# Maxima and scores of causal attention as 32-partition products from packed rows

## The edit

Each batch's high and low parts are now written to DRAM in the projection phase, laid out per head: 32 rows for a head, as four slots of 8. For queries these are high, high, low, low, and for keys high, low, high, ones in the first row. One slot's rows of 128 come back as one load each of `q_pack` and `k_pack`, three slots ahead. The maxima are products over the first 24 rows of a head's 32 partitions, and the scores over all 32; the last slot of `q_pack` gets the negated maxima in its first row. `q_own`, `k_own` and the 16-bit copies are gone. Two products of the same head in one bank share one mask product of 256 columns; where a bank takes two different heads, TensorE waits for its own first mask product before it starts the second head. The attention phase begins once all stores have landed.

```diff
 # projection phase, on the sync engine
+            def store(packs, b, slot, rows):
+                place = packs[128 * G * b:128 * G * (b + 1), :].rearrange("(h s d) n -> h s d n", s=SLOTS_K, d=DK)
+                sp.dma_start(place[:, slot, :, :], rows).then_inc(packed, 16)
+
+            for b in range(NB):
+                cols = slice(b * L, (b + 1) * L)
+                sp.wait_ge(hi_done, 2 * b + 2)
+                store(io["q_packs"], b, 0, q_hi[:, cols])
+                store(io["q_packs"], b, 1, q_hi[:, cols])
+                store(io["k_packs"], b, 0, k_hi[:, cols])
+                store(io["k_packs"], b, 2, k_hi[:, cols])
+                sp.wait_ge(lo_done, b + 1)
+                store(io["q_packs"], b, 2, q_lo[:, cols])
+                store(io["q_packs"], b, 3, q_lo[:, cols])
+                store(io["k_packs"], b, 1, k_lo[:, cols])
+                if b == 0:
+                    sp.wait_ge(unit_rows_done, 1)
+                store(io["k_packs"], b, 3, unit_rows[:])
+            sp.wait_ge(packed, 16 * 8 * NB)
...
 # projection phase, GpSimd and ScalarE
-            with pool.Fori(0, NB) as b:
-                pool.wait_ge(hi_done, b * 2 + 1)
-                nc.gpsimd.tensor_copy(q_bf[:, bass.ds(b * L, L)], q_hi[:, bass.ds(b * L, L)])
...
-                act.wait_ge(hi_done, 2 * b + 2)
-                nc.scalar.activation(k_bf[:, cols], k_hi[:, cols], ACT.Copy)
...
 # attention phase, on the sync engine
-                for slot, piece in ((1, k_hi), (2, k_lo), (3, k_hi)):
-                    sp.dma_start(k_pack[S_ROW * slot:S_ROW * (slot + 1), par, :], piece[src, cols]).then_inc(k_in[par], 16)
-                for slot, piece in ((1, q_hi), (2, q_hi), (3, q_lo)):
-                    sp.dma_start(q_pack[S_ROW * slot:S_ROW * (slot + 1), par, :].bitcast(F32), piece[src, cols])\
-                        .then_inc(q_in[par], 16)
+                rows = bass.ds(u * 128, 128)
+                sp.dma_start(k_pack[:, g, :].bitcast(F32), io["k_packs"][rows, :]).then_inc(k_in[g], 16)
+                sp.dma_start(q_pack[:, g, :].bitcast(F32), io["q_packs"][rows, :]).then_inc(q_in[g], 16)
...
 # VectorE
-            def own_head(b, g, j):
-                rows = slice(S_ROW * g, S_ROW * (g + 1))
-                nc.vector.tensor_scalar(q_own[rows, g, j, :], q_bf[rows, bass.ds(b * L, L)],
-                                        head_mask[rows, j:j + 1], None, ALU.mult).then_inc(q_own_done, 1)
...
 # TensorE, maxima
-                for j, i, c in FILLS[f]:
-                    nc.tensor.matmul(bank[:, c:c + 128 * (i + 1)], q_own[:, gv, j, i * 128:(i + 1) * 128],
-                                     k_bf[:, bass.ds(bv * L, 128 * (i + 1))], start=True, stop=False)
-                    last = nc.tensor.matmul(bank[:, c + 128 * i:c + 128 * (i + 1)], ident_bf[:], above[:],
+
+                def products(j, i, c, opens=True):
+                    rows = slice(S_ROW * j, S_ROW * j + MAX_ROW)
+                    nc.tensor.matmul(bank[:, c:c + 128 * (i + 1)], q_pack[rows, gv, i * 128:(i + 1) * 128],
+                                     k_pack[rows, gv, 0:128 * (i + 1)], start=opens, stop=False)
+
+                def hide_later(c, n):
+                    return nc.tensor.matmul(bank[:, c:c + 128 * n], ident_bf[:], above[:, 0:n, :].rearrange("p a n -> p (a n)"),
                                             start=False, stop=True)
+
+                parts = FILLS[f]
+                if len(parts) == 2 and parts[0][0] == parts[1][0]:
+                    for at, (j, i, c) in enumerate(parts):
+                        products(j, i, c, at == 0)
+                    last = hide_later(parts[1][2] - 128, 2)
+                else:
+                    for at, (j, i, c) in enumerate(parts):
+                        if at:
+                            last.then_inc(head_done, 1)
+                            pe.wait_ge(head_done, v * 2 + (f + 1) * 2 // NF)
+                        products(j, i, c)
+                        last = hide_later(c + 128 * i, 1)
                 last.then_inc(fill_done, 1)
...
 # TensorE, scores
-                    last = nc.tensor.matmul(ab_ps[:, at:at + n], k_own[:, par, j, kt * 128:(kt + 1) * 128],
-                                            q_pack[:, par, L - n:L], start=True, stop=True)
+                    last = nc.tensor.matmul(ab_ps[:, at:at + n], k_pack[head, g, kt * 128:(kt + 1) * 128],
+                                            q_pack[head, g, L - n:L], start=True, stop=True)
...
-                last = nc.tensor.matmul(c_ps[:, 256 * (j % 2):256 * (j % 2) + 256], k_own[:, par, j, 256:384],
-                                        q_pack[:, par, 256:512], start=True, stop=True)
                 if j % 2:
-                    last.then_inc(c_done, 1)
+                    pe.wait_ge(c_half, pair + 1)
+                last = nc.tensor.matmul(c_ps[:, 256 * (j % 2):256 * (j % 2) + 256], k_pack[head, g, 256:384],
+                                        q_pack[head, g, 256:512], start=True, stop=True)
+                last.then_inc(c_done if j % 2 else c_half, 1)
...
 # ScalarE and GpSimd
-                for j in (2, 3):
-                    nc.scalar.activation(k_own[:, g % 2, j, :], k_pack[:, g % 2, :], ACT.Copy,
-                                         scale=head_mask[:, j:j + 1]).then_inc(own_act, 1)
...
-                for j in (0, 1):
-                    nc.gpsimd.tensor_tensor(k_own[:, g % 2, j, :], k_pack[:, g % 2, :],
-                                            head_mask[:, j:j + 1].broadcast_to([128, L]), ALU.mult).then_inc(own_pool, 1)
```

More of the change, by code:

```diff
@@ L33 @@
 S_ROW = HG * DK
+SLOTS_K = S_ROW // DK
+MAX_ROW = (SLOTS_K - 1) * DK
 CONSTS, CONST_COLS = {}, 0
@@ L71, in qkv_phase @@
         q_hi, q_lo, k_hi, k_lo = (keep[n] for n in ("q_hi", "q_lo", "k_hi", "k_lo"))
-        q_bf, k_bf, v_all = keep["q_bf"], keep["k_bf"], keep["v_all"]
+        v_all = keep["v_all"]
         x = sb("x", [128, NT, D])
@@ L92, in qkv_phase @@
         hi_done, lo_done = sem("hi_done"), sem("lo_done")
-        set_in, zeroed = sem("set_in"), sem("zeroed")
-        one_rows = sb("one_rows", [128, 1])
+        zeroed = sem("zeroed")
+        first_row, unit_rows = sb("first_row", [128, 1]), sb("unit_rows", [128, L])
+        first_row_done, unit_rows_done, packed = sem("first_row_done"), sem("unit_rows_done"), sem("packed")
         block = ctx.enter_context(nc.Block())
@@ L100, in _ @@
             v_aug = keep["v_aug"]
[L101 to L104, removed]
             for part, value in ((slice(0, DK), 0.0), (slice(DK, 2 * DK), 1.0), (slice(2 * DK, 32), 0.0)):
                 nc.gpsimd.memset(v_aug[:, :, :, :, part].rearrange("p a t j d -> p (a t j) d"), value)
-            nc.gpsimd.memset(keep["k_pack"][:], 0.0).then_inc(zeroed, 1)
-            pool.wait_ge(set_in, 32)
+            nc.gpsimd.memset(unit_rows[:], 0.0).then_inc(zeroed, 1)
             pool.wait_ge(zeroed, 1)
-            nc.gpsimd.tensor_scalar(keep["k_pack"][:].rearrange("p a n -> p (a n)"),
-                                    keep["k_pack"][:].rearrange("p a n -> p (a n)"), one_rows[:], None, ALU.add)
-            with pool.Fori(0, NB) as b:
-                pool.wait_ge(hi_done, b * 2 + 1)
-                nc.gpsimd.tensor_copy(q_bf[:, bass.ds(b * L, L)], q_hi[:, bass.ds(b * L, L)])
+            pool.wait_ge(first_row_done, 1)
+            nc.gpsimd.tensor_scalar(unit_rows[:], unit_rows[:], first_row[:], None, ALU.add).then_inc(unit_rows_done, 1)
         @block.sync
@@ L229, in _ @@
             dve.wait_ge(w_in, 48)
+            nc.vector.reduce_sum(first_row[:], ident[:, 0:128:DK], AX.X).then_inc(first_row_done, 1)
             inverse_root(1)
@@ L299 @@
 SLOT_ORDER = "s0 t s1 f2 w0 f2 w1 f1 w2 w3 f2 s2 f1 s3 f2".split()
-OWN_AT = (0, 2, 5, 8)
 def attention_phase(nc, io, keep):
@@ L312, in attention_phase @@
         pb = lambda n, w: ctx.enter_context(nc.psum_tensor("b_" + n, [128, w], F32))
[L313 to L316, removed]
+        v_all, ident = keep["v_all"], keep["ident"]
+        q_pack, k_pack, v_aug = keep["q_pack"], keep["k_pack"], keep["v_aug"]
+        sums, den = io["sums"], keep["den"]
         den_in, den_done, recip_out = sem("den_in"), sem("den_done"), sem("recip_out")
-        k_own = sb("k_own", [128, 2, HG, L], F32R)
         probs = sb("probs", [128, 2, 2, PAIR])
@@ L323, in attention_phase @@
         above_f = sb("above_f", [128, 128])
-        ident_bf, above = sb("ident_bf", [128, 128], BF16), sb("above", [128, 128], BF16)
+        ident_bf, above = sb("ident_bf", [128, 128], BF16), sb("above", [128, 2, 128], BF16)
         ab_ps, c_ps, o_ps = pb("ab_ps", 2048), pb("c_ps", 512), pb("o_ps", 512)
@@ L328, in attention_phase @@
         const_in, const_cast, waited = sem("const_in"), sem("const_cast"), sem("waited")
-        k_in = [sem(f"k_in{i}") for i in range(2)]
-        q_in = [sem(f"q_in{i}") for i in range(2)]
+        k_in = [sem(f"k_in{g}") for g in range(G)]
```

(87 more changed lines are left out.)

## What the kernel has to compute

```python
h = _layernorm(x) * (1 + ca) + sa
q, k, v = jnp.split(h @ W_qkv + b_qkv, 3, axis=-1)      # each to (8, 16, 512, 8)
scores = jnp.einsum('bhqd,bhkd->bhqk', q, k) / np.sqrt(DK)
scores = jnp.where(causal[None, None], scores, -jnp.inf)
attn = jax.nn.softmax(scores, axis=-1)
out = jnp.einsum('bhqk,bhkd->bhqd', attn, v)
x = x + ga * (out.transpose(0, 2, 1, 3).reshape(Bx, Lx, Dx) @ W_out + b_out)
# then a mixture of 8 experts, two per token, on 4096 tokens; the change does not touch it
```

## Baseline

| | |
|---|---|
| median of 3 runs (lowest, highest) | 770.46 us (769.4, 773.23) |
| profiled execution, its time and its span | 772.35 us, 770.6 us |
| TensorE products, busy share of the span | 80% |
| TensorE weight loads | 58% |
| VectorE, ScalarE, GpSimd | 74%, 55%, 52% |
| mean granted TensorE clock | 0.89 |
| DMA in all | 55.94 MB, mean 73 GB/s |

### Profiler output for the unedited kernel

One profiled execution on the slowest core, in us unless ns is written; L12 is line 12 of the kernel. 1 busy time (PEld: TensorE's weight loads), 2 busy tenths in 40 slices (PEclk: granted clock), 3 DMA queues, 4 the chain that ended last, 5 costly groups with the idle time before them and its releaser, 6 DMA issues. The chain is left out here.

```text
span 770.6 us, 15723 instructions
## 1 busy us (share of the span) xinstructions
PE 612.9 (80%) x4488; PEld 444.1 (58%) x4489; DVE 573.2 (74%) x1283; ACT 426.2 (55%) x765; POOL 404.0 (52%) x592
## 2 busy tenths in 40 slices
PE   3778899999999999999965444048999999999910
PEld 2444555555555555555554433037888888888810
DVE  5967888888888888888517997984666666666687
ACT  2653677777777777777821233124555555555532
POOL 5120455555555555555627544356666666666435
PEclk9985999999999999999987555578999999999965
DMA  5010122222222222222278910001111111111165
GB/s 144 0 26 21 46 67 66 69 69 63 62 69 69 69 69 69 69 68 71 60 196 220 329 57 30 0 0 42 49 46 46 44 44 46 46 45 46 34 180 158
DMA packets 50886, 55.94 MB, mean 73 GB/s; under 512 B 7456, under 2 KB 32544, under 8 KB 50848
## 3 DMA queue, kind: packets, MB, share of 16 engines
q1 hardware_dynamic: 45168, 44.91, 20.6%
q0 software_dynamic: 4672, 9.45, 4.5%
q10 hardware_dynamic: 1008, 1.11, 0.6%
HBM read 25.04 MB, written 17.56 MB: 55 GB/s over the span
## 5 line engine op out<-in xcount | busy, mean ns | idle before, releaser
L450 DVE TENSOR_REDUCE b_row_max<-b_max_ps 128x1 f32<-128x512 f32 (+2 forms) x384 | 175.1, 508 | 48.9 <-PE b_max_ps L486 43.6
L642 POOL TENSOR_SCALAR_AFFINE_SELECT b_probs<-b_probs 128x256 f32<-128x256 f32 (+1 forms) x320 | 109.2, 369 | 160.3 <-ACT b_probs L596 160.0
L596 ACT ACTIVATE b_probs<-b_ab_ps 128x1024 f32<-128x1024 f32 x128 | 128.8, 1020 | 27.4 <-PE b_ab_ps L509 27.3
L484 PE MATMUL b_max_ps<-k_bf,q_own 128*128 (+4 forms) x512 | 127.6, 315 | 9.6 <-DVE b_above L457 4.3
L484 PEld LDWEIGHTS b_max_ps<-k_bf,q_own 128*128 128x128 bf16 x512 | 50.4, 98 | 91.3 <-DVE b_row_max L450 52.2
L1220 POOL DMA_INDIRECT y_rows<-d_y,dst x72 | 70.9, 985 | 55.5 <-DVE d_y L1387 55.5
L486 PE MATMUL b_max_ps<-b_above,b_ident_bf 128*128 128x128 bf16 x512 | 97.2, 226 | 0.0
L509 PE MATMUL b_ab_ps<-q_pack,b_k_own 128*128 128x512 f32 (+2 forms) x384 | 92.8, 350 | 1.0 <-POOL b_k_own L636 0.4
L1373 DVE TENSOR_TENSOR d_g<-d_silu,d_ps 128x512 f32<-128x512 f32 x72 | 49.5, 688 | 53.7 <-ACT d_silu L1321 36.9
L531 PE MATMUL b_o_ps<-b_probs,v_aug 128*32 128x512 f32 (+3 forms) x1024 | 87.6, 441 | 2.4 <-POOL b_probs L642 2.4
L1214 POOL DMA_INDIRECT d_h<-h_rows,src x72 | 69.7, 969 | 31.7 <-issue 21.5
(11 more groups left out here) (200 smaller groups left out, 1255.9 us busy)
## 6 DMA issues: line engine op xcount, KB each, us to landing
sums<-out_T SPq DMA_DIRECT2D x32, 256.0 KB, 2.0
k_pack<-k_hi SPq DMA_DIRECT2D x64, 64.0 KB, 2.0
q_pack<-q_hi SPq DMA_DIRECT2D x64, 64.0 KB
w_lo<-in_w_T SPq DMA_DIRECT2D x4, 1024.0 KB, 8.9
d_y_both<-y_rows SPq DMA_DIRECT2D x8, 512.0 KB, 7.2
a_x<-in_x SPq DMA_DIRECT2D x4, 512.0 KB, 8.2
k_pack<-k_lo SPq DMA_DIRECT2D x32, 64.0 KB, 1.9
q_pack<-q_lo SPq DMA_DIRECT2D x32, 64.0 KB
```

The costliest lines, as they stand in the source:

```text
L450: last = nc.vector.reduce_max(row_max[:, par, i, j:j + 1], bank[:, c:c + 128 * (i + 1)], AX.X)
L484: nc.tensor.matmul(bank[:, c:c + 128 * (i + 1)], q_own[:, gv, j, i * 128:(i + 1) * 128], k_bf[:, bass.ds(bv * L, 128 * (i + 1))], start=Tr ...
L596: nc.scalar.activation(probs[:, par, pair, 1024 * j:1024 * (j + 1)], ab_ps[:, 1024 * j:1024 * (j + 1)], ACT.Exp, scale=scale).then_inc(exp ...
L642: nc.gpsimd.affine_select(out=p, in_=p, pattern=pattern, compare_op=ALU.is_ge, fill=0.0, base=0, channel_multiplier=-1).then_inc(masked, 1)
```

## Measured

Run time went up by 47.0%.

The changed kernel takes 1132.52 us (1131.43 to 1136.7) against 770.46 us: a ratio of 1.470, 95% interval 1.465 to 1.475. The profiled execution's span is 1129.7 us. The forecast was 829 us, in a range of 796 to 858.

What follows compares the result with a forecast made beforehand. The prediction took TensorE to set the pace in attention. To 770.5 us it added 31 us for slots (1.0 us over 31 slots) and 28 us for stores ahead of attention, giving 829 us, range 796 to 858.

Steps and rivals of the forecast that it cites:

- The terms on which the direction rested: Attention slots 1.0 us longer, 31 us over 31 slots, and stores ahead of attention, 28 us.
- added 0.6 to 1.6 us: Each attention slot: net lengthening by 32-bit maxima products and mask waits, likeliest 1.0 us, 31 us over 31 slots.
- The delay by the stores: Ahead of attention: 16.8 MB of stores at 285 GB/s end near 80 us instead of 49; 28 us net.
- The wide 32-bit form: Maxima products in attention turn from 16-bit to 32-bit operands; with mask waits, likeliest net 1.0 us a slot.
- 0.9 for streaming: Maxima products in attention: 5120 columns at 0.57 instead of 0.39 ns each, 0.9 us more a slot.
- 0 to 1.5 for loads: Sixteen maxima products a slot: 32-bit weight loads less hidden behind a short mask, up to 94 ns each, 1.5 us.
- 0.4 for waits: TensorE in each attention slot: two waits for its own mask product, about 0.2 us each.
- 0.7 given back: TensorE's waiting for maxima, 7.3 us in five slots at most; 0.7 us a slot returned by copies taken off VectorE.
- The overlap counted for the faster side: In attention, heads in separate rows overlap, helping make a slot 1.2 us shorter, 753 us in all; faster had chance 0.09.

## Looking back

### Why the prediction was wrong

The direction, slower, was right; the size was far off: 829 us forecast, 1132.5 measured. The terms on which the direction rested make 51 of the 362 us. Attention runs in 32 slots, each for four heads of one batch, and the numbers below are by slot where not said otherwise.

**The main cause of the measured outcome is the half clock.** Once all score and maxima products run over 32 and 24 of the 128 partitions, TensorE is granted 0.50 of its clock through all of attention although it is busy 99.4 of every 100 us. With nothing changed but the rows of both kinds of product, 128 again, the granted clock is 1.00 and the kernel takes 825 us instead of 1132. The prediction took the slot of the kernel before, at its full clock, added 0.6 to 1.6 us, and never asked whether the new products would keep that clock. That is the step that failed: the half clock alone costs some 8.4 us a slot (the table below), 259 us in all.

Dense instructions did not help: with the mask products left out, so that narrow products follow each other, the clock stayed at 0.50 (960 us). Nor are the changes between 24 rows and 128 what holds the clock down: with only the scores wide all of them remain, and whole slots ran at 1.00. Each kind of narrow product takes part: with only the maxima wide the clock was a mixture (0.73 to 0.91 in stretches of 50 us, 926 us); with only the scores wide it was 0.58 from 100 to 150 us and 0.86 to 1.00 behind that (924 us). And five mask products in place of one, 8192 more columns of full-row work in every slot, brought the clock to 1.00 in whole slots, which then took 15.98 us, and left it at 0.50 in others, which took 27.76; the kernel took 1140 us. What decides between the two levels in such a mixture is not shown.

The Trainium skill, "TensorE: Matmul & The Clock Gate", section "What's actually happening", says that the clock follows "how busy the PE has been recently". By the busy share of the profile that does not hold here: 99.4% busy at 0.50. The rows of the array that a product uses matter too: with the same operands over 128 rows TensorE was busy 49.1 of 50 us, and the clock was 1.00.

**The second cause is the change between 24 rows and 128.** The prediction priced the new maxima as 32-bit products that stream more slowly, load their weights in 190 ns and wait twice for a mask, 0.6 to 1.6 us a slot. At full clock, behind the weighted sums, a narrow product of 512 columns and its 128-row mask took 0.59 us; the same with a 128-row product 0.39; the 16-bit pair of the kernel before 0.28 (220.20 to 220.48). A slot has twelve masks, and twelve times the 0.20 us make 2.4. That is near the 2.1 us between the slots: 12.97 with narrow maxima and 10.85 with wide ones, both with wide scores. The prediction did not have this term. The Trainium skill, "TensorEngine Tiling (Array Packing)", section "Key Properties", names it: "Changing tiling mode (not just tile) drains the TensorE". The 0.20 us above is what that came to here for one pair, on the way in and out together.

**The terms that the prediction did have came to about the right sum, in part by luck.** The delay by the stores: 28 us forecast, 23.4 measured, mainly because the DMA engines moved 323 GB/s and not the estimated 285. The wide 32-bit form: 1.0 us a slot forecast, 0.91 measured (10.85 against 9.94), of which TensorE's waits for its own mask product are 0.48 (0.24 each, 0.2 forecast). Together that is 59 us forecast, and the kernel with 128-row products took 51 us more than the kernel before in the same job (825.35 against 774.27).

Within these terms two steps do not hold. The prediction's own parts of a slot, 0.9 for streaming, 0 to 1.5 for loads, 0.4 for waits and 0.7 given back, add up to 0.6 to 2.1 us, not 0.6 to 1.6. And the 0.7 us of TensorE's waits for VectorE did not come back: in the kernel before TensorE was idle only 2.1 of 50 us, 0.4 us a slot, and the weight loads of the maxima waited 7.3 us in 50 for VectorE's reductions both there and with 128-row products. The freed VectorE, GpSimd and ScalarE gave at most what TensorE had left, for it sets the pace.

**The overlap counted for the faster side is real but small.** A narrow score and a narrow maximum on different rows started 0.01 us apart. From the start of the pair to the end of its group 1.68 us passed (403.45 to 405.13) at half clock, where a score group alone took 1.34 us and a maxima pair 0.94 us (0.73 and 0.21): 0.6 us saved, twice a slot. The clock took far more. The Trainium skill, "TensorEngine Tiling (Array Packing)", section "Key Properties", says that different tiles can load weights and compute in parallel; the trace agrees.

The slot of the changed kernel at full clock can be estimated from the kernel with five mask products. Its 8192 added columns cost 27.76 - 20.93 = 6.83 us at half clock, so 3.41 at full, and 15.98 - 3.41 is 12.57 us.

The 362 us, put together:

| part | how it is read | us |
|---|---|---|
| attention starts later, behind 16.8 MB of stores | first product at 75.70 instead of 52.29 us | 23 |
| 32-bit operands and own waits | 31 x (10.85 - 9.94) | 28 |
| narrow maxima between full-row masks, at full clock | 31 x (12.97 - 10.85) | 66 |
| narrow scores, which overlap with maxima, at full clock | 31 x (12.57 - 12.97), an estimate | -12 |
| half clock | 31 x (20.93 - 12.57), an estimate | 259 |
| sum | measured 362 | 364 |

The slots are means of the steady part. The sum comes so close because two things that it leaves out nearly cancel: the first two slots of the kernel after took only 13.5 and 16.2 us, and some 11 us were added ahead of the first group of transposes and behind the last. By the same rows the changed kernel would be slower even at full clock, at an estimated 875 us (770.5 + 23 + 81). Not tried: the narrow kernel without the stores, and narrow products of a 16-bit type.

### What to carry to other kernels

Before products are cut down to a few rows of the array, ask two things of the profile: what granted clock the stretch has now, and whether enough full-row work stays in it to keep that clock. A busy share near 100% is no answer; look at the clock first and at the lengths of instructions afterwards. Narrow products that take turns with full-row ones pay for every change, 0.20 us for a pair here; whether groups of them would pay less in all was not tried. Where TensorE sets the pace, a masked 128-row product can stay as it is: a group of scores took 1.32 us over 128 rows and 1.34 over 32 at the same clock, so the zeros cost no time.

### What the hardware showed that was not expected

- The granted clock stayed at 0.50 for 600 us of products over 24 and 32 rows, with TensorE busy 596.7 us of them, and with masks of 128 rows in between. The stretch view of the kernel after, 100 to 700 us:

```profile
100.00:700.00 600.00, 596.71 (x2283) 310.27 (x2282) 207.01 (x404) 185.27 (x258) 95.58 (x287) 0.50 0.11 38
```

- More work took almost no more time: 8192 more columns a slot, 1140 us against 1132. Slots of that kernel took 15.98 us at full clock and 27.76 at half, with the same instructions.
- Narrow 32-bit scores streamed as fast as 128-row ones at the same clock: 1.34 and 1.32 us for a group.
